# A branch over a fallback path, taken by each engine alone, with the last additions in its other arm

**Trace summary.** The page is one execution under the profiler, slowest core; times in us unless marked ns, Lnnn a source line. Parts: engine busy times, 40 slices in busy tenths (PEclk is TensorE's granted clock), DMA queues, the critical chain, the costliest instruction groups (busy, mean ns, idle before and its releaser), DMA issues.

```text
span 540.7 us, 8222 instructions
## 1 busy us (share of the span) xinstructions
PE 522.4 (97%) x3015; PEld 355.2 (66%) x3015; DVE 257.2 (48%) x681; ACT 167.6 (31%) x344; POOL 227.2 (42%) x221
## 2 busy tenths in 40 slices
PE   6999999899999999999999999999999999999995
PEld 2445544445466878788778787787887877884432
DVE  1887779999922313423323233133233233244781
ACT  4776697776121121112112121221211211210000
POOL 4062163664162255354354355453544643544000
PEclk9999999999999999999999999999999999999998
DMA  9947286879456599999999999999999999988992
GB/s 301 376 177 265 89 274 223 310 209 404 185 150 224 183 328 326 363 318 336 347 293 338 340 300 335 339 299 362 309 333 352 332 347 354 288 140 166 367 410 86
DMA packets 53996, 155.15 MB, mean 287 GB/s; under 512 B 7296, under 2 KB 8832, under 8 KB 52416
## 3 DMA queue, kind: packets, MB, share of 16 engines
q1 hardware_dynamic: 34192, 109.47, 54.3%
q0 software_dynamic: 16320, 40.39, 31.1%
q10 hardware_dynamic: 3440, 4.72, 2.4%
HBM read 116.28 MB, written 38.28 MB: 286 GB/s over the span
## 4 chain that ended last, share of the span: by engine, by line
PE 65%; DMA 13%; DVE 11%; issue 4%; SPq 2%; ACT 2%; POOL 1%; POOLq 0%; DVEq 0%; ACTq 0%
PE bank L883 28%; PE bank L897 9%; PE bank L752 6%; PE bank L770 6%; DMA out<-y,table 5%; PE bank L872 5%; PE bank L904 5%; PE bank L653 4%; DMA raw_down<-in_sh_down 3%; DMA odd_sum<-y,table 3%; DMA gu_w<-out 2%; DVE x L1173 2%; DVE bn L1176 2%; DVE ones_hi L1238 1%; PE bank L641 1%
## 5 line engine op out<-in xcount | busy, mean ns | idle before, releaser
L883 PE MATMUL bank<-gxT,gu_w 128*128 128x128 f32 x1536 | 182.1, 275 | 0.0
L883 PEld LDWEIGHTS bank<-gxT,gu_w 128*128 128x128 f32 x1536 | 176.5, 192 | 0.3 <-issue 0.3
L1396 DVE TENSOR_TENSOR hidT<-bank,eg 64x128 f32<-64x128 f32 x192 | 55.7, 290 | 185.5 <-ACT eg L1114 183.8
L576 POOL DMA_INDIRECT out<-y,table x33 | 52.2, 1580 | 115.8 <-DVE y L1405 78.6
L752 PE MATMUL bank<-xnT,upT 128*128 128x512 f32 x192 | 88.0, 598 | 1.1 <-ACT sg L1015 0.7
L1104 ACT ACTIVATE gxT<-bank 128x512 f32<-128x512 f32 x64 | 38.2, 597 | 127.0 <-PE bank L872 127.0
L582 POOL DMA_INDIRECT gx<-rows_dram,table x64 | 63.0, 984 | 27.3 <-issue 15.8
L576 POOL DMA_INDIRECT odd_sum<-y,table x31 | 49.0, 1581 | 46.7 <-DMA odd_sum<-y,table 41.6
L1114 ACT ACTIVATE eg<-bank 128x256 f32<-128x256 f32 x64 | 24.6, 384 | 135.6 <-PE bank L883 135.6
L897 PE MATMUL bank<-dn_w,hidT 128*128 128x512 f32 x128 | 65.6, 594 | 0.5 <-DVE hidT L1396 0.5
L752 PEld LDWEIGHTS bank<-xnT,upT 128*128 128x128 f32 x192 | 34.4, 190 | 36.9 <-issue 34.2
(11 more groups left out here) (174 smaller groups left out, 435.0 us busy)
## 6 DMA issues: line engine op xcount, KB each, us to landing
gu_w<-in_gate_up SPq DMA_DIRECT2D x64, 768.0 KB, 9.7
dn_w<-in_down SPq DMA_DIRECT2D x32, 768.0 KB, 11.0
x<-in_x SPq DMA_DIRECT2D x4, 1024.0 KB, 13.8
feat_dram<-feat SPq DMA_DIRECT2D x16, 256.0 KB, 3.5
out<-shid SPq DMA_DIRECT2D x8, 512.0 KB, 3.9
odd_sum<-shid SPq DMA_DIRECT2D x8, 512.0 KB, 4.7
rows_dram<-rows ACTq DMA_DIRECT2D x4, 1024.0 KB, 9.4
gu_w<-out SPq DMA_DIRECT2D x4, 1024.0 KB, 9.8
```

Source lines behind the costliest of these rows:

```text
L576: pool.indirect_dma_start(sums[lane(e)], bass.IndirectOffsetOnAxis(ap=table[:, e:e + 1], axis=0), y[:, e % YB, :], None, compute_op=ALU.ad ...
L883: last = nc.tensor.matmul(GU[e % 2][:, m * P:(m + 1) * P], gu_w[:, e % U, c, m * P:(m + 1) * P], gxT[:, e % 2, c, :], start=(c == 0), stop ...
L1396: last = nc.vector.tensor_tensor(hidT[h[1], q % 3, h[0], :], GU[v][u[1], u[0] * P:(u[0] + 1) * P], eg[g[1], g[0] * P:(g[0] + 1) * P], ALU. ...
```

**Old kernel.**

- time, median of 3 runs (lowest to highest): 543.1 us (542.33 to 543.19)
- profiled execution, its time: 543.84 us
- profiled execution, its span: 540.7 us
- TensorE matmul busy: 522.4 us (97%)
- VectorE busy: 257.2 us (48%)
- GpSimd busy: 227.2 us (42%)
- ScalarE busy: 167.6 us (31%)
- last matmul, start and length of its group: 523.73 us, 10.57 us
- last instruction that the profile shows on VectorE: 534.34 us, 0.69 us

**Reference program.**

```python
x = x + gat(ctx_512, adj=layernorm(x), ...)      # two 8-head graph attention layers; layernorm(x) serves as "adjacency"
h = layernorm(x)
scores = softmax(h @ gate_w.T); topk_w, topk_idx = top_k(scores, 6)          # 64 experts, at most 128 tokens each
routed = scatter_add(buf_tok, (silu(g) * u) @ down * buf_w)                  # g, u = split(h[buf_tok] @ gate_up)
shared = silu(h @ shared_gate.T) * (h @ shared_up.T) @ shared_down.T
return x + routed + shared
```

**Patch.** The engines' programs are no longer inside a block; they are called one after the other and each ends with a wait for `flag_ready`, which VectorE raises behind `judge()`. Each engine then loads the flag and branches. The arm for flag 1 begins with a barrier of all engines and holds the general path. The new arm for flag 0 holds the last four additions and the last four stores, with SyncE's wait for all stores. Most of the diff's lines only change their indentation; without these it is:

```diff
     k.out_stored = ctx.enter_context(nc.semaphore("out_stored"))
+    k.flag_ready = ctx.enter_context(nc.semaphore("flag_ready"))
...
-        with nc.Block() as block:
-            @block.sync
-            def _(sp):
+        def sync_program(sp):
...
                 for b in range(B - 1):
                     store_out(b)
+            def last_stores():
+
                 for t in range(TB):
                     store_last(t)
+                sp.wait_ge(out_stored, k.stores)
 
-            @block.gpsimd
-            def _(pool):
+            k.last_stores = last_stores
+            sp.wait_ge(k.flag_ready, 1)
+
+        def gpsimd_program(pool):
...
+            pool.wait_ge(k.flag_ready, 1)
 
-            @block.tensor
-            def _(pe):
+        def tensor_program(pe):
...
                 for u in range(total_units - LATE, total_units):
                     unit(u)
+            pe.wait_ge(k.flag_ready, 1)
 
-            @block.scalar
-            def _(act):
+        def scalar_program(act):
...
+            act.wait_ge(k.flag_ready, 1)
 
-            @block.vector
-            def _(dve):
+        def vector_program(dve):
...
                     if FORCE_GENERAL:
                         link(nc.vector.memset(k.flag[:], 1))
+                dve.sem_inc(k.flag_ready, 1)
...
                 merge(0, last)
+
+            def last_additions():
+
                 for t in range(last * TB, NT):
                     shared_down(t)
 
+            k.last_additions = last_additions
+
+        sync_program(nc.sync)
+        gpsimd_program(nc.gpsimd)
+        tensor_program(nc.tensor)
+        scalar_program(nc.scalar)
+        vector_program(nc.vector)
+
...
-        stage(sync=lambda sp: sp.wait_ge(k.out_stored, k.stores))
+        stage(sync=lambda sp: sp.wait_ge(k.out_stored, 16 * (B - 1)))
...
         main_block(nc, k, a)
         flag = nc.values_load(k.flag[0:1, 0:1], min_val=0, max_val=1)
         with nc.If(flag > 0):
+            nc.all_engine_barrier()
             general_block(nc, k, a)
             general_experts(nc, k, a)
+        with nc.Else():
+
+            k.last_additions()
+            k.last_stores()
         nc.end_ifs()
-        nc.sync.wait_ge(k.out_stored, k.stores)
```

More of the change, by code:

```diff
@@ new lines, in tensor_program, with begin_turn, nodes_turn, weight_turn @@
+        def tensor_program(pe):
+            def begin_turn(what):
+                if turn[what] >= 2:
+                    pe.wait_ge(turn_sb, turn[what] - 1)
+                return XT[turn[what] % 2]
+            def nodes_turn(b):
+                pe.wait_ge(nodes_in[b], 16)
+                to = begin_turn(("nodes", b))
+                for t in range(TB):
+                    last = nc.tensor.transpose(to[:, t * P:(t + 1) * P], nodes[:, b * TB + t, :], k.ident[:])
+                last.then_inc(turn_done, 1)
+            def weight_turn(j):
+                parts, r, dst = wt[j]
+                if j == 0:
+                    pe.wait_ge(raw_in, 64)
+                to = begin_turn(("wt", j))
+                for q, src in enumerate(parts):
+                    last = nc.tensor.transpose(to[:, q * r:(q + 1) * r], src, k.ident[0:r, 0:r])
+                last.then_inc(turn_done, 1)
+            def xn_turn(n):
+                pe.wait_ge(xn_ready, n + 1)
+                to = begin_turn(("xn", n))
+                for c in range(KC):
+                    last = nc.tensor.transpose(to[:, c * P:(c + 1) * P], rows[:, (n // TB) % 2, n % TB, c * P:(c + 1) * P],
+                                               k.ident[:])
+                last.then_inc(turn_done, 1)
+            def first_layer(b, c):
+                m = b * KC + c
+                if c == 0:
+                    pe.wait_ge(turn_sb, turn[("nodes", b)] + 1)
+                if m >= 2:
+                    pe.wait_ge(l1_exp, m - 1)
+                nc.tensor.matmul(L1[c % 2][:], w0[:].rearrange("f (p c) -> f c p", c=KC)[:, c, :], ctxT[:, b % 2, :],
+                                 start=True, stop=True).then_inc(l1_done, 1)
+            def second_layer(b, t):
+                n = b * TB + t
+                if n >= 2:
+                    pe.wait_ge(s2_ready, n - 1)
+                if n == 0:
+                    pe.wait_ge(w1_in, 16)
+                for c in range(KC):
+                    if t == 0:
+                        pe.wait_ge(h1_ready, b * KC + c + 1)
+                    last = nc.tensor.matmul(L2[t % 2][:], h1T[:, b % 2, c, t * P:(t + 1) * P], w1[:, :, c, :],
+                                            start=(c == 0), stop=(c == KC - 1))
+                last.then_inc(l2_done, 1)
+            def gate(b):
+                pe.wait_ge(turn_sb, turn[("xn", b * TB + TB - 1)] + 1)
+                to = begin_turn(("lg", b))
+                for c in range(KC):
+                    for h in range(2):
+                        last = nc.tensor.matmul(to[h * E:(h + 1) * E, 0:N // 2], k.gateT[:, c, :],
+                                                xnT[:, c, b * N + h * N // 2:b * N + (h + 1) * N // 2],
+                                                start=(c == 0), stop=(c == KC - 1))
+                last.then_inc(turn_done, 1)
+            def turn_logits(b):
+                pe.wait_ge(turn_sb, turn[("lg", b)] + 1)
+                if b >= 2:
+                    pe.wait_ge(lo_ready, b - 1)
+                elif b:
+                    pe.wait_ge(s2_ready, NT)
+                else:
+                    pe.wait_ge(colsum_read, 1)
+                for q in range(2):
+                    last = nc.tensor.transpose(RANKS[b].rearrange("p (h q e) -> p q h e", h=2, q=2)[:, q, :, :],
+                                               lgT[:, q * P:(q + 1) * P], k.ident[:])
+                last.then_inc(logits, 1)
+            def place(b):
+                pe.wait_ge(sel_ready, b + 1)
+                if b:
+                    pe.wait_ge(seen_ready, b)
+                else:
+                    nc.tensor.matmul(POS[:, RPOS], k.tri[:], rest[:], start=True, stop=True)
+                mine = sel[:, b * TB:(b + 1) * TB, :]
+                last = nc.tensor.matmul(RANKS[b], k.tri[:], mine.rearrange("p t e -> p (t e)"), start=True, stop=False)
+                if b:
+                    last = nc.tensor.matmul(RANKS[b], k.eighth[:],
+                                            seen[:, b:b + 1, :].broadcast_to([P, TB, E]), start=False, stop=False)
+                for t in range(TB - 1):
+                    nc.tensor.matmul(RANKS[b][:, (t + 1) * E:TB * E], k.upto[:],
+                                     mine[:, t:t + 1, :].broadcast_to([P, TB - 1 - t, E]), start=False, stop=False)
+                for t in range(1, TB):
+                    last = nc.tensor.matmul(RANKS[b][:, 0:t * E], k.strict[:],
+                                            mine[:, t:t + 1, :].broadcast_to([P, t, E]), start=False, stop=(t == TB - 1))
+                last.then_inc(pos_done, 1)
+            def invert(b):
+                pe.wait_ge(onehot_ready, b + 1)
+                if b == 0:
+                    pe.wait_ge(colsum_read, 2)
+                for t in range(TB):
+                    for g in range(EG):
+                        last = nc.tensor.matmul(TBL[:, g * 64:(g + 1) * 64], ones_hi[:, t, g].rearrange("p a e -> p (a e)"),
+                                                ones_lo[:, t, :, g * 8:(g + 1) * 8],
+                                                start=(b == 0 and t == 0 and g == 0), stop=(b == B - 1 and t == TB - 1),
+                                                skip_group_check=True)
+                last.then_inc(tbl_done, 1)
+            def invert_rest():
+                pe.wait_ge(resthot_ready, 1)
+                pe.wait_ge(s2_ready, NT)
+                for g in range(EG):
+                    last = nc.tensor.matmul(RTB[:, g * 64:(g + 1) * 64], rest_hi[:, g].rearrange("p a e -> p (a e)"),
+                                            rest_lo[:, :, g * 8:(g + 1) * 8], start=True, stop=True)
+                last.then_inc(resttbl_done, 1)
+            def collect(to, of, picks, at_):
+                for lo_ in range(SLO):
+                    last = nc.tensor.matmul(POS[:, to], picks[:, at_(lo_) * SHI:(at_(lo_) + SLO) * SHI],
+                                            of[:, :, lo_, :], start=(lo_ == 0), stop=(lo_ == SLO - 1))
+                return last
+            def bank_free(u):
+                before = bank_before(u)
+                if u >= total_units - LATE and (before is None or bank_of(u) == 1):
+                    pe.wait_ge(hid_ready, E)
+                    pe.wait_ge(gxT_ready, E)
+                    pe.wait_ge(y_ready, E)
+                if before is None:
+                    pe.wait_ge(l1_exp, NT)
+                elif before[1] >= 2 * SC:
+                    pe.wait_ge(x3_ready, before[0] * TB + before[1] - 2 * SC + 1)
+                else:
+                    pe.wait_ge(shid_ready if before[1] % 2 else sg_ready, before[0] * SC + before[1] // 2 + 1)
```

(337 more changed lines are left out.)

1377 lines of the change are left out of this document (507 added, 870 removed).

**Forecast.** TensorE was taken to set the pace until 534.30 us, then its jump (1.1 us gained) or the last store (2.7 us gained) ends the kernel. It took 1.9 us off 543.1: 541.2 us, 539.4 to 542.7 in 8 of 10 cases.

**Effect.** Run time went down by 0.72%.

The changed kernel takes 539.05 us (median of 3 runs, 538.66 to 539.22) against 543.1 us: 4.05 us less, a ratio of 0.9928 with a 95% interval of 0.9906 to 0.9951. The span of the profiled execution falls from 540.7 to 537.3 us, its time from 543.84 to 538.66 us. So the part of the time that lies outside the span falls too, from 3.14 to 1.36 us.

A forecast was written before the change was run, and what follows sets the result against it.

The forecast's parts named there:

- the jump behind the last store: Kernel's end: some 3.4 us after the last byte read as engines leaving together, reading the flag, jumping and fetching code.
- VectorE and SyncE have room: Before the last additions and stores: flag, jump and fetch fit, with over 6 us of room on VectorE, similar on SyncE.
- The way to a slower kernel: VectorE's jump costs over 8 us, four additions run after TensorE's end: about 544.7 us; chance of slower 0.08.
- TensorE still has flag, jump and fetch ahead of it: After TensorE's last product at 534.30 us: it only then reads the flag, jumps and fetches code, at 5.3 us.
- TensorE's chain: From the last product at 534.30 us through flag, jump and fetch at 5.3 us: ends at 539.6 us, 1.1 us gained.
- The store's chain: Last store lands at 537.25 us plus a short close; if it ends last, near 538 us: 2.7 us gained.
- the barrier had been a good part of the old detour: Condition at the kernel's end: if the barrier was much of the common 5.3 us, the store ends last, 2.7 us gained.
- further close: A short close after the last store's landing at 537.25 us, putting the end near 538 us.

**Why the prediction was right in direction and too small.**

**The main cause.** Before, all five engines met behind the last store and only then loaded the flag, tested it and jumped over the general path. The kernel without any branch took 538.39 us beside 544.12 us for the kernel before: that detour cost 5.7 us. The change took 539.05 us beside 543.1 us, 4.05 us less (on another chip 539.64 beside 545.15, 5.5 us less), because each engine now makes the detour while TensorE's dispatched products still run, and what is left after the last store is issued is its landing of 1.9 us.

**That the time goes to the jump behind the last store: right.** The prediction read the 3.4 us between the last store's landing and the end of the span as barrier, flag, jump and code fetch, from the empty stretch and the small packets alone. The lines of the sequencers show it, counted from the end of the store's issue: barrier 0.35 us, flag load 0.75 us, test 0.4 us, and 3.7 us from SyncE's branch to its next instruction, with five packets of the instruction queues in between. That these packets are the code at the target is still a reading. The Trainium skill ("Runtime: NRT & Kernel Launch", on instruction fetch mechanics) says that a taken branch whose target isn't in the fetched window makes the engine wait for a DMA fetch of the target page. The trace agrees as far as it goes: the five packets stand in those 3.7 us. "Advanced Engine Details and Errata" (the Trainium skill, control flow timing) gives about 108 ns for a compare-and-branch; on four engines of the kernel before the instruction itself took less, 50 to 72 ns, and the 3.7 us stand behind it.

**That VectorE and SyncE have room: right, with less of it than thought.** The prediction let VectorE's jump delay the early additions, as only the fourth, which waits for TensorE, counts. VectorE's branch was at 523.9 us and its first addition at 529.25 us, 5.3 us behind the branch's end and 2.6 us later than before, in the stretch in which three stores of 1 MB ran. The fourth addition still waited for TensorE. The way to a slower kernel that it named, a jump of over 8 us on VectorE and about 544.7 us, was nearly 3 us off; and its price doesn't follow from its rows, as three additions of 0.69 us behind TensorE's end put the store's landing from 537.25 to 539.3 us, still ahead of the old span's end at 540.7.

**That TensorE still has flag, jump and fetch ahead of it from 534.30 us, the end of its last product: wrong, and this is the step that made the forecast small.** It gave TensorE's chain an end at 539.6 us, a gain of only 1.1 us; the other chain, the store's, gave 2.7 us, and the forecast of 541.2 us, 1.9 us gained, is the middle of the two. TensorE's sequencer doesn't wait for the array: it loaded the flag at 526.4 us, and its branch ended at 530.8 us, 3.5 us before the last product did. In the kernel before the sign of this was there: the drain at the end of the block stood on TensorE from 526.4 us, 7.9 us long, so its sequencer had been done by then. Where a barrier with such a drain was put back ahead of the branch, with the additions and stores still in the new arm, the kernel took 546.89 us beside 544.12 us: then TensorE's wait does lie in front of the jump, and the change loses. Without the wrong step the prediction's own sum gives 543.1 - 2.7 = 540.4 us, still 1.35 us too much; the next two terms are in that rest.

**The store's chain, put at near 538 us: 0.7 us too late.** This chain was to end the span only if the barrier had been a good part of the old detour. It did end it, at 537.3 us with the store's landing, though the barrier was no such part; there is no further close inside the span.

**Left out of the sum: the time outside the span.** The forecast took it as fixed. It fell from 3.14 to 1.36 us between the profiled executions. Before, seven packets of the instruction queues followed the span's end, after the change none. With the branches separated and the additions and stores ahead of them it was 1.44 us, without any branch 1.29 us, and with all engines jumping together 9 us before the end 1.59 us (medians; the kernel before on the same chip 2.75). So the longer time goes with the engines' common jump shortly before the end, not with the lack of the new arm; how the jump makes it longer was not isolated.

**Which part of the change did it.** With the branches separated alone the kernel took 540.9 us, beside 539.64 us for the whole change and 545.15 us for the kernel before: three quarters of the gain by the medians, though the two intervals overlap. The rest, 1.5 us by the traces, is the stores' new place: SyncE has jumped before it issues them, and then has only the last one's landing left. Moving the additions bought nothing that the times show: with the additions ahead of the branch and only the stores in the new arm, the executions at a clock of 0.999 or 1.0 took 539.19 to 539.9 us, those of the change 539.29 to 539.64. The prediction left open whether the barrier was a good part of the 5.3 us from the end of the store's issue to the end of the span. The barrier's own cost is nil where no branch follows (the kernel without a branch kept it). It cost because it made all engines jump at once and last: SyncE's jump took 3.7 us among five and 2.4 and 2.7 us where only VectorE jumped near it. That the five slow one another at the fetch of code is a guess from these lengths; it was not isolated.

**What to carry to other kernels.**

A branch over a far block costs microseconds after the compare, so let each engine take it where that engine has time, and without a barrier: a barrier that drains TensorE turns dispatched work, behind which the jump would hide, into time ahead of the jump. Leave behind the branch the short work that has to wait anyway (here the last stores), and check that its engine's jump ends before its first input comes. Ask the profile for the lines of branch and flag load: the sequencers' instructions don't show as busy, and an engine's sequencer can be many products ahead of its array.

**What the runs showed of the hardware that was not expected.**

- TensorE's sequencer ran 7.9 us ahead of its array (drain from 526.4 us before the array's end at 534.3 us), some 18 products at the 0.43 us from one weight load to the next. "Advanced Engine Details and Errata" (the Trainium skill, engine queue depths) gives TensorE a queue of 64; the trace doesn't contradict it, as 18 products with a weight load each stay under that.
- A jump has no fixed price: from SyncE's branch to its next instruction 3.7 us with all five engines, 2.4 and 2.7 us nearly alone; on VectorE, up to its first addition, 4.2 us with all five and 5.3 us beside large stores.
- The last store of 256 KB took 2.2 or 2.3 us from issue to landing in the kernel before, with the change and without a branch, and 2.8 to 3.2 us in the three runs in which VectorE had branched just before it was issued; why was not isolated.
- The time outside the span isn't a constant: 1.2 to 1.5 us with the branches separated or absent; for the kernel before 1.8 to 3.7 us.
